# Graph attention with routed experts: VectorE reads router results one slot later, ScalarE makes the exponentials ahead of the accumulators

## The edit

Nothing is computed in another way. On ScalarE the exponentials of the router's logits are made before the copies of the four accumulators instead of after them, and the exponential of the gap between the two best one slot later. On VectorE the sum of exponentials, the gap, the ranks with the weights and places that follow, the addition of the router's bias to the logits, the search for the best experts, and the copy of the raw scores move to the slot after the one in which they stood.

```diff
--- before.py
+++ after.py
@@ -759,16 +759,16 @@
                     if n + 1 < STEPS:
                         to_hi(n + 1)
                     if s == 0:
+                        if exists(G - 3):
+                            act.wait_ge(route, (G - 3) * ROUTES + R_IDXF)
+                            act.activation(exout[:, :, :], exin[:, :, :], ACT.Exp).then_inc(exout_ready, 1)
                         if exists(G - 1):
                             take_out(G - 1)
                         if exists(G - 2):
                             copy_turned(G - 2, 0)
-                        if exists(G - 3):
-                            act.wait_ge(route, (G - 3) * ROUTES + R_IDXF)
-                            act.activation(exout[:, :, :], exin[:, :, :], ACT.Exp).then_inc(exout_ready, 1)
                     if s == 2 and exists(G - 2):
                         hidden_relu(G - 2, 0)
-                    if s == 2 and exists(G - 3):
+                    if s == 3 and exists(G - 3):
                         act.wait_ge(route, (G - 3) * ROUTES + R_PDIF)
                         act.activation(edif[:, :], pdif[:, :], ACT.Exp).then_inc(edif_ready, 1)
                     if s == 3 and G % 2 == 1 and bn is not None:
@@ -1081,27 +1081,27 @@
                         choose(G - 3)
                     if s == 1 and exists(G - 3):
                         select(G - 3)
-                        sum_up(G - 3)
                     if s == 1 and odd:
                         score_top(bn)
                     if s == 2 and exists(G - 3):
+                        sum_up(G - 3)
+                    if s == 3 and exists(G - 3):
                         probability_gap(G - 3)
-                    if s == 3 and exists(G - 3):
                         label(G - 3)
                     if s == 3 and odd:
                         row_bounded(bn)
-                    if s == 4 and exists(G - 3):
+                    if s == 5 and exists(G - 3):
                         weight_first(G - 3)
                         ranks(G - 3)
                     if s == 4 and exists(G - 2):
                         out_rstd(G - 2, 1)
-                    if s == 5 and exists(G - 3):
+                    if s == 6 and exists(G - 3):
                         positions_int(G - 3)
-                    if s == 5 and exists(G - 2):
+                    if s == 6 and exists(G - 2):
                         add_bias(G - 2, 0)
                     if s == 5 and odd:
                         token_mean(bn)
-                    if s == 6 and exists(G - 2):
+                    if s == 7 and exists(G - 2):
                         find_index(G - 2, 0)
                     if s == 7 and odd:
                         row_copy(bn)
@@ -1109,11 +1109,11 @@
                         elu(G - 1, s // 8)
                     if s == 12 and exists(G - 1):
                         out_rstd(G - 1, 0)
-                    if s == 13 and exists(G - 2):
+                    if s == 14 and exists(G - 2):
                         add_bias(G - 2, 1)
-                    if s == 14 and exists(G - 2):
+                    if s == 15 and exists(G - 2):
                         find_index(G - 2, 1)
-                    if s == 14 and even:
+                    if s == 15 and even:
                         score_copy(bn)
                     if s % 8 in (3, 4, 5, 6) and exists(G - 1):
                         reciprocal(G - 1, s // 8 * QUAD + s % 8 - 3)
@@ -1147,32 +1147,32 @@
 
                     if s == 0 and odd:
                         score(bn)
-                    if s == 1 and exists(G - 3):
+                    if s == 2 and exists(G - 3):
                         invert_sum(G - 3)
                     if s == 2 and odd:
                         relative(bn)
                     if s in (1, 2) and exists(G - 2):
                         for tile in range(QUAD + (s - 1) * 2, QUAD + (s - 1) * 2 + 2):
                             out_moments(G - 2, tile)
-                    if s == 3 and exists(G - 3):
+                    if s == 4 and exists(G - 3):
                         one_more(G - 3)
                     if s == 4 and odd:
                         token_scale(bn)
-                    if s == 4 and exists(G - 3):
+                    if s == 5 and exists(G - 3):
                         weight_gap(G - 3)
                         positions(G - 3)
                     if s == 4 and exists(G - 2):
                         out_shift(G - 2, 1)
                     if s == 5 and odd:
                         token_bias(bn)
-                    if s == 5 and exists(G - 2):
+                    if s == 6 and exists(G - 2):
                         find_best(G - 2, 0)
                     if s in (9, 10) and exists(G - 1):
                         for tile in range((s - 9) * 2, (s - 9) * 2 + 2):
                             out_moments(G - 1, tile)
                     if s == 12 and exists(G - 1):
                         out_shift(G - 1, 0)
-                    if s == 13 and exists(G - 2):
+                    if s == 14 and exists(G - 2):
                         find_best(G - 2, 1)
                     if s == 15 and exists(G - 2):
                         differences(G - 2)
```

## What the kernel has to compute

```python
    def _L0_gnn_ref(x, adj, W, a):
        alpha = 0.2
        h = jnp.matmul(x, W)
        ...
        e = jax.nn.leaky_relu(s1[:, :, None] + s2[:, None, :], negative_slope=alpha)
        attention = jnp.where(adj[None, :, :] > 0, e, NEG_BIG)
        attention = jax.nn.softmax(attention, axis=-1)
        h_prime = jnp.matmul(attention, h)
        return jax.nn.elu(h_prime)

    def _L0_ffn_ref(features, router_w1, router_b1, router_w2, router_b2, expert_w1, expert_b1, expert_w2, expert_b2, expert_w3, expert_b3):
        rh = jax.nn.relu(features @ router_w1 + router_b1)
        expert_logits = jax.nn.softmax(rh @ router_w2 + router_b2, axis=-1)
        top_w, top_i = jax.lax.top_k(expert_logits, TOP_K)
        routing_weights = jax.nn.softmax(top_w, axis=-1)
        ...
        combined = jnp.sum(sel * routing_weights[..., None], axis=2)
        return combined

    x = x + _L0_gnn_ref(_layernorm(x, axis=-1), adj, L0_gnn_W, L0_gnn_a)
    x = x + _L0_ffn_ref(_layernorm(x, axis=-1), ...)
```

## The kernel as it stood

| | |
|---|---|
| time, median of 3 runs | 2027.64 us (2025.58 to 2030.32) |
| profiled execution | 2027.49 us, span 2025.8 us |
| TensorE matmul, busy | 1754.6 us (87%) |
| TensorE weight load, busy | 1429.4 us (71%) |
| VectorE, busy | 1493.6 us (74%) |
| ScalarE, busy | 1302.4 us (64%) |
| GpSimd, busy | 848.8 us (42%) |

### Its profile

One profiled execution on the slowest core, in us unless ns is written; L12 is line 12 of the kernel. 1 busy time (PEld: TensorE's weight loads), 2 busy tenths in 40 slices (PEclk: granted clock), 3 DMA queues, 4 the chain that ended last, 5 costly groups with the idle time before them and its releaser, 6 DMA issues. The chain is left out here.

```text
span 2025.8 us, 30278 instructions
## 1 busy us (share of the span) xinstructions
PE 1754.6 (87%) x8828; PEld 1429.4 (71%) x8829; DVE 1493.6 (74%) x3360; ACT 1302.4 (64%) x2142; POOL 848.8 (42%) x572
## 2 busy tenths in 40 slices
PE   3999999999999999999999625999999898899893
PEld 3767777777777777777777414877777787787772
DVE  4898788788887887887888544766766676676672
ACT  3358576676674775766766623877767676677672
POOL 0000054144323522541444342566665666666565
PEclk9999999999999999999999757999999999999997
DMA  7632334234225334342322433555555555555544
GB/s 265 212 118 78 99 120 133 69 128 144 92 92 154 97 98 130 115 141 66 118 74 84 157 139 114 111 93 111 89 92 109 91 90 105 97 90 107 94 68 49
DMA packets 156874, 224.56 MB, mean 111 GB/s; under 512 B 14448, under 2 KB 131824, under 8 KB 156784
## 3 DMA queue, kind: packets, MB, share of 16 engines
q1 hardware_dynamic: 103936, 151.85, 23.4%
q0 software_dynamic: 52848, 71.61, 20.5%
HBM read 131.53 MB, written 91.87 MB: 110 GB/s over the span
## 5 line engine op out<-in xcount | busy, mean ns | idle before, releaser
L532 PE MATMUL acc<-arena 128*128 128x512 f32 x3072 | 797.1, 410 | 86.1 <-DVE arena L832 85.8
L532 PEld LDWEIGHTS acc<-arena 128*128 128x128 f32 x3072 | 576.7, 192 | 251.8 <-DVE arena L832 107.2
L1334 POOL DMA_INDIRECT out<-bytes,token x280 | 470.0, 1678 | 310.6 <-DMA out<-bytes,token 156.1
L492 POOL DMA_INDIRECT lists<-xrow,pos x256 | 363.0, 1418 | 431.4 <-DVE logits L946 166.2
L667 ACT ACTIVATE arena<-q,faint 128x1024 fp32r<-128x1024 f32 x256 | 293.3, 1146 | 144.3 <-DVE q L825 143.8
L832 DVE SCALAR_TENSOR_TENSOR arena<-q,faint,arena 128x1024 fp32r<-128x1024 f32 x256 | 326.3, 1275 | 0.0
L825 DVE SCALAR_TENSOR_TENSOR q<-r_row,bent,bytes 128x1024 f32<-128x1024 f32 x256 | 325.2, 1271 | 0.0
L1414 ACT ACTIVATE relu<-ps_a,bias 128x512 f32<-128x512 f32 x280 | 193.0, 689 | 147.1 <-DVE a_lo L1484 73.4
L1484 DVE TENSOR_TENSOR a_lo<-relu,a_hi 128x512 fp32r<-128x512 f32 x280 | 191.2, 692 | 100.4 <-ACT a_hi L1416 86.0
L1416 ACT ACTIVATE a_hi<-ps_a,bias 128x512 fp32r<-128x512 f32 x280 | 192.0, 686 | 0.0
L1379 PE MATMUL ps_y<-arena,a_hi 128*128 x1120 | 185.4, 287 | 0.0
(11 more groups left out here) (166 smaller groups left out, 2506.9 us busy)
## 6 DMA issues: line engine op xcount, KB each, us to landing
bytes<-lists SPq DMA_DIRECT2D x70, 520.0 KB, 4.3
xbuf<-x SPq DMA_DIRECT2D x56, 512.0 KB, 3.9
xres<-x SPq DMA_DIRECT2D x32, 512.0 KB, 5.4
xrow<-adjT SPq DMA_DIRECT2D x32, 512.0 KB, 4.7
out<-xres SPq DMA_DIRECT2D x32, 512.0 KB, 3.0
xT_tok<-xT SPq DMA_DIRECT2D x56, 256.0 KB, 3.6
r_row<-row_terms SPq DMA_DIRECT2D x16, 512.0 KB, 4.5
bytes<-L_ffn_expert_w SPq DMA_DIRECT2D x18, 256.0 KB, 5.7
```

The source lines that it names most:

```text
L492: pool.indirect_dma_start(A["lists"], bass.IndirectOffsetOnAxis(ap=pos[:, g % 2, u, k:k + 1].bitcast(U32), axis=0), xrow[:, g % 2, u, :], ...
L532: done = pe.matmul(acc[a][:, :], gs[:, s, cols], ps[:, n % PRING, ins], start=(s == 0 and i == 0), stop=(s == SLOTS - 1 and i == 2), skip_ ...
L1334: pool.indirect_dma_start(A["out"], bass.IndirectOffsetOnAxis(ap=token[:, s, h, u:u + 1].bitcast(U32), axis=0), y[:, s, h, u, :], None, bo ...
```

## Timing with the edit

Slower: a run takes 0.66% more time than it did.

The kernel after takes 2039.7 us (median of 4 runs, 2037.13 to 2041.89) against 2027.16 us before: a ratio of 1.0066 with a 95% interval of 1.0051 to 1.0081. It is slower, by 0.66%; 2024 us had been forecast, which is faster. The profiled execution took 2039.9 us.

What follows compares the result with a forecast made beforehand. TensorE was taken to bound 300 to 1100 us, its steps nearly back to back, waiting only for VectorE's low halves. 2027.6 - 12 (even groups) + 9 (odd groups) gave about 2024.5 us; expected 2024, range 2009 to 2041.

Steps and rivals of the forecast that it cites:

- the scatters' wait would eat what odd groups gain: Six odd groups: ScalarE's wait before normalising swallows whatever is gained ahead of it; each group 1.5 us longer, 9 us.
- the one that made 1.5 of 2 us: Odd groups: positions some 2 us later, less what an earlier start of the other loads gives, leaving 1.5 us each.
- the moved searches: Even groups: index searches fall into slots 7 and 15 beside the wide ELU, returning some stall savings; no separate size.
- the even groups gain 12 us: TensorE's stalls at slots 1 and 6 (0.64 and 1.51 us) shrink: 2 us off each of six even groups that route.
- VectorE's waits were worth little: 300 to 1100 us: most VectorE waits (25.6, 37.5, 12.9 us) should go, worth only what TensorE loses by them.
- the exponentials ahead of the accumulators cost nothing: ScalarE's exponentials before the accumulators: no cost to TensorE, which waits longer for p_lo there; 0 us.
- The way named as the strongest to the other side: Scatters end a full slot later, about 3.5 us per odd group, clock falls longer: 2038 us; slower by over 0.2%: 0.32.

## Looking back

### Why the forecast of a gain was wrong

The main cause: the change makes VectorE write the positions of the oldest group one slot later, the sixteen scatters that they release end 3.2 us later, and in odd groups ScalarE must wait for the last of them before it may write normalised rows into the buffer that they read. That wait went from 15.5 to 37.5 us over the six odd groups that route, and these groups took 24.2 us more. With the wait alone taken away, by counting the two halves of the scatters apart so that ScalarE waits only for the half whose rows it overwrites, groups 3 to 14 (six odd, six even) fell from 835.9 to 806.3 us; the same edit in the kernel before brought them from 824.5 to 808.2 us. Of the 11.4 us that the change added to these groups, the wait thus explains 13.3, and the rest of the change is worth 1.9 us the other way. With the routing chain alone put back into its former slots the kernel took 2014.06 us, a ratio of 0.9953 to the kernel before (2023.09 us on that chip). With only the positions and the search of the first half's logits behind them one slot later, the kernel before took 2058.48 us, a ratio of 1.0184.

A group is sixteen slots long; in each of them VectorE makes the low half of the attention weights, for which TensorE's step of that slot waits. Point by point:

**That the scatters' wait would eat what odd groups gain: right, but sized at little more than a third.** The forecast made each odd group 1.5 us longer, 9 us in six; measured were 4.0 us in each, 24.2 us in all. The step that failed is the one that made 1.5 of 2 us: that the positions would be about 2 us later, *less* what an earlier start of the other loads gives. The start was well judged: the scatters began 17.9 us after slot 0's low half before and 20.2 us after it now, 2.3 us later. But nothing came off that, and two terms came on top. The first is 0.9 us: from the start of the first to the end of the last, the sixteen scatters of an odd group took 33.63 us instead of 32.69 (medians). In each odd group one transfer of the sixteen holds GpSimd for long. Timeline of GpSimd before, the long one and the last one of the group:

```profile
687.38 8.45 POOL L492 DMA_INDIRECT lists<-xrow,pos  x1 [0.30 <-issue]
...
710.92 1.62 POOL L492 DMA_INDIRECT lists<-xrow,pos  x1 [0.30 <-issue]
```

and after:

```profile
685.67 9.01 POOL L492 DMA_INDIRECT lists<-xrow,pos  x1 [0.30 <-issue]
...
713.37 1.69 POOL L492 DMA_INDIRECT lists<-xrow,pos  x1 [0.30 <-issue]
```

The long one lasted 0.56 us longer. Before, it is the sixth of the group, after it the fourth: it comes when the sync engine issues the store of the row terms (at 686.76 us before, at 685.61 after), 0.4 us earlier than before as counted from slot 0, while the scatters had moved to a later time. In every odd group that routes, in all six kernels run, the long one starts with that store or up to 0.63 us behind it; in group 15, which has no such store, no scatter took over 2.1 us. Its place among the sixteen is not what makes them take longer: with the routing chain alone put back it was the sixth again, and the sixteen took 33.64 us. The last scatter ended 3.2 us later relative to slot 0, and ScalarE was let go 55.4 us after slot 0's low half instead of 52.1. What GpSimd waits for in that transfer, and whether the earlier store is what costs the 0.9 us, no run here settles.

The second term is 0.8 us, and it lies behind the wait: the index search of the second half now stands in slot 15, beside the ELU. Timeline of VectorE, the low halves of slots 14 and 15, first before, then after with the start of the search between them:

```profile
717.41 1.28 DVE L832 SCALAR_TENSOR_TENSOR arena<-q,faint,arena 128x1024 fp32r<-128x1024 f32 x1
...
720.93 1.28 DVE L832 SCALAR_TENSOR_TENSOR arena<-q,faint,arena 128x1024 fp32r<-128x1024 f32 x1
```

```profile
719.93 1.28 DVE L832 SCALAR_TENSOR_TENSOR arena<-q,faint,arena 128x1024 fp32r<-128x1024 f32 x1
...
722.53 0.08 DVE L957 MATCH_VALUE_LOAD bidx<-best,logits 128x8 f32 x1
...
724.27 1.28 DVE L832 SCALAR_TENSOR_TENSOR arena<-q,faint,arena 128x1024 fp32r<-128x1024 f32 x1
```

The second follows the first by 3.52 us before and by 4.34 us after. The forecast named the moved searches for the even groups, without a number, and put nothing for them in the odd ones. So 2.3, 0.9 and 0.8 us stand where 1.5 us had been forecast.

ScalarE goes on 1.65 us behind the end of the last transfer's bar before (712.54 to 714.19) and 1.66 after (715.06 to 716.72). The Trainium skill, in Perfetto Trace Analysis under DMA Instruction, SWDGE (GPSIMD), says that the bar ends when the descriptors have been written and not when the data has moved; by that reading the trace agrees.

**What the wait costs TensorE beside its length.** In the traced odd group TensorE stood still for 5.74 us instead of 2.07, and the step behind that took 5.24 us instead of 4.60, where such a step takes 3.02 us at the full clock. The table by stretches shows the granted clock (the first number behind the engines' busy times) over one odd group, before, after, and after with the halves counted apart:

```profile
662.00:726.30 64.30, 60.72 (x273) 47.96 (x274) 55.47 (x122) 47.66 (x75) 29.43 (x17) 0.97 0.34 107
```

```profile
661.30:729.60 68.30, 61.22 (x274) 48.60 (x275) 55.11 (x122) 46.18 (x75) 30.37 (x17) 0.95 0.31 101
```

```profile
649.10:712.80 63.70, 59.83 (x275) 47.12 (x275) 55.09 (x122) 47.73 (x78) 30.38 (x17) 1.00 0.34 109
```

The clock has two levels, 2.4 and 1.2 GHz; without the wait the group runs at the upper one throughout. In every odd group that routes, before and after, the step behind the wait is a slow one (4.4 to 5.5 us); with the halves counted apart no step of these groups took over 3.4 us. The slow step is no part of the 4.0 us, which the three terms above make up; in the kernel before it shows at the start of the even group behind it (next point).

**That the even groups gain 12 us: right in sum, in part by luck.** Six even groups gained 12.8 us, 2.1 each. But TensorE's stalls on the low halves in one even group fell only from 4.14 us (five stalls) to 3.18 (three). In the same group a slow step went away, timeline of TensorE before, then after:

```profile
782.66 4.53 PE L532 MATMUL acc<-arena 128*128 128x512 f32 x12
```

```profile
784.76 3.00 PE L532 MATMUL acc<-arena 128*128 128x512 f32 x12
```

That is 1.5 us of the 3.6 that this group gained. By the starts of TensorE's steps, the stretch from slot 0 to slot 2 became 10.9 us shorter over the six even groups and that from slot 13 to 14 by 3.5 us, around the slots in which VectorE had waited for exponentials (slot 1) and raw scores (slot 14). The stretch from slot 6 to 7 became 5.2 us longer: there the index search now stands beside the ELU, and this is the part that the forecast let come back without a number.

A part of the gain only makes good what the scatters' wait had cost. In the kernel before, step 1 of an even group started 5.24 us behind step 0; after, 4.04 us; and in the kernel before with nothing but the halves counted apart, 4.18 us. So with the halves counted apart in both kernels, even groups differ by only 0.7 us (71.4 and 70.7 on average). What sets the slow steps within even groups was not tried.

**That VectorE's waits were worth little: right, and more so than thought.** The waits for logits, raw scores, exponentials and ranks fell from 93.9 us to nothing between 300 and 1100 us. VectorE's wait for TensorE's projections rose by 86.5 us in the same stretch, from 26.4 to 112.9. VectorE had been early in any case; most of what was removed turned into a wait for TensorE.

**That the exponentials ahead of the accumulators cost nothing: right.** At the start of the odd group TensorE's first step waits 1.07 us for the low half, as it had waited 1.09, with the table load and the exponentials now ahead of the accumulators' copies. The kernel with the routing chain put back kept these exponentials ahead and was faster than the kernel before.

**Not in the forecast: the end of the stage.** Behind the last attention step the three last groups are routed and scattered one after the other, and one slot more there is one slot more at the end. Timeline of VectorE, the positions of the first of them, before and after:

```profile
1138.27 0.17 DVE L1030 CAST pos<-posf 128x16 int32<-128x16 f32 x1
```

```profile
1149.65 0.17 DVE L1030 CAST pos<-posf 128x16 int32<-128x16 f32 x1
```

That is 11.38 us later, while the copies of the last accumulators, at 1124.08 and 1131.94 us, are 7.86 us later: the difference, 3.5 us, is the slot; at its end VectorE waits for ScalarE to split a weight. With the routing chain put back the stretch from group 15 on was 73.6 us again, where it had been 72.8 before and 77.2 after.

**Not in the forecast either: the first groups.** Group 3 began 4.4 us earlier in the profiled execution after; that this makes up for the end of the stage is luck. The forecast left out the later copy of the raw scores in group 0, where no routing runs yet; no run shows it alone as the cause. Kernels without that part of the change began group 3 at 242.0 to 243.2 us, and those with it at 237.6, 240.7 and 242.2 us, so this gain is not a firm one.

The way named as the strongest to the other side, the scatters a full slot later and the clock down for longer, was given as about 3.5 us in each odd group and 2038 us. It is close to what happened: the last scatter ended 3.2 us later, an odd group took 4.0 us more (0.8 of them from the index search), and the time is 2039.7 us. It had been taken for the less likely case.

### What to carry to other kernels

A read that an engine makes one slot later is also a result that is written one slot later. Before such a move, follow the result forward to whoever must wait for the work that it starts, here through sixteen transfers of GpSimd to the reuse of a buffer: with 2.37 us of waiting in the trace that end was already binding, so the 3.2 us of delay had to be paid in full and none of the lead on the way counted. Where one semaphore counts a whole batch of transfers and the next writer needs only half of the buffer, count the halves apart; that alone gave the kernel before 0.8%. The Trainium skill, in DMA: Bandwidth & Descriptors under Two DMAs through the same engine are not ordered, says that nothing orders transfers across the sixteen DMA engines and that the full count of the semaphore is what tells that data has landed; by that a half count on the shared semaphore would not do, and no run here tried one.

### What the runs showed that I had not expected

One indirect transfer in each odd group holds GpSimd for 8.45 us before and 9.01 after, where most take 1 to 2 us; from group to group these numbers repeat within 0.1 us. It stands by the store of the row terms and not at the same place among the sixteen. And a wait on ScalarE that in the attention only odd groups had, 15.5 us in all, cost about its length and mostly elsewhere: without it groups 3 to 14 took 16.3 us less, 7.1 of them in the odd groups and 9.2 in the even ones, at a granted clock that rose from 0.98 to 0.99 over these groups.
